# Attention kernel: the two heads of a pair placed in the two row halves of TensorE's array

## The edit

Each head has its three terms of 16 rows, the two rows for the maxima among them, in one half of the partitions: even heads from partition 0, odd heads from partition 64. q and k share one tile of the same layout, and no rows of zeros are needed. The matmuls of the two heads of a pair, with 48 or 50 rows each, follow each other directly. The fills come in groups of two, one head in each half, in two banks of the ring; the first of a group waits until both banks are free. The first query tiles hold fewer heads in one bank. The tiles are loaded with 12 DMAs in place of 9 for a chunk, and GpSimd sets all of k's room to one in place of q's to zero.

```diff
-PAIR = 2 * HD
-ROWS = 3 * PAIR
+HALF = P // 2
+ROWS = 3 * HD
 ROWSM = ROWS + 2
+TERMS = ((0, 0), (0, 1), (1, 0))
 VW = 32
 JU = sum(CT * (c + 1) for c in range(QC))
 STEPS_BEFORE = [sum(CT * (a + 1) for a in range(c)) for c in range(QC + 1)]
 LEAD = 22
-QK_LOADS, V_LOADS = 9 * 16, 16
+QK_LOADS, V_LOADS = 12 * 16, 16
...
-        self.q = sbuf(nc, ctx, f"q_sb{b}", [P, UH, S], F32R)
-        self.k = sbuf(nc, ctx, f"k_sb{b}", [P, PAIRS, S], F32R)
+        self.qk = sbuf(nc, ctx, f"qk_sb{b}", [P, 2, PAIRS, S], F32R)
         self.v = sbuf(nc, ctx, f"v_sb{b}", [P, KT, UH, VW])
         self.loaded = [ctx.enter_context(nc.semaphore(f"loaded{b}_{c}")) for c in range(QC)]
         self.v_loaded = [ctx.enter_context(nc.semaphore(f"v_loaded{b}_{c}")) for c in range(QC)]
 
+    def q(self, h, rows, toks):
+        at = HALF * (h % 2)
+        return self.qk[at:at + rows, 0, h // 2, toks]
+
+    def k(self, h, rows, toks):
+        at = HALF * (h % 2)
+        return self.qk[at:at + rows, 1, h // 2, toks]
+
+    def max_rows(self, h, toks):
+        at = HALF * (h % 2) + ROWS
+        return self.qk[at:at + 2, 0, h // 2, toks]
+
     def load(self, sp, qk_scratch, v_scratch, g, c):
 
         b, here = self.b, slice(c * CH, (c + 1) * CH)
         toks = slice(b * S + c * CH, b * S + (c + 1) * CH)
-        for r in range(3):
-            for at, part in ((0, (0, 0, 1)[r]), (D, (0, 1, 0)[r])):
-                rows = qk_scratch[part, bass.ds(g * (UH * HD) + at, UH * HD), toks]
-                if at:
-                    sp.dma_start(self.k[PAIR * r:PAIR * (r + 1), :, here].bitcast(F32),
-                                 rows.rearrange("(pair r) t -> r pair t", r=PAIR)).then_inc(self.loaded[c], 16)
-                else:
-                    rows = rows.rearrange("(pair e r) t -> e r pair t", e=2, r=HD)
-                    for e in range(2):
-                        row = PAIR * r + HD * e
-                        sp.dma_start(self.q[row:row + HD, e:UH:2, here].bitcast(F32), rows[e]).then_inc(self.loaded[c], 16)
+        for r, term in enumerate(TERMS):
+            for x, part in enumerate(term):
+                rows = qk_scratch[part, bass.ds(x * D + g * (UH * HD), UH * HD), toks].rearrange(
+                    "(pair e r) t -> e r pair t", e=2, r=HD)
+                for e in range(2):
+                    row = HALF * e + HD * r
+                    sp.dma_start(self.qk[row:row + HD, x, :, here].bitcast(F32), rows[e]).then_inc(self.loaded[c], 16)
...
-            for n in range(2):
-                inverse_deviation(n)
-                for h in range(2 * n, 2 * n + 2):
-                    pool.memset(unit0.q[0:ROWS, h].bitcast(F32), 0.0).then_inc(q_zero, 1)
+            inverse_deviation(0)
+            pool.memset(unit0.qk[:, 1].bitcast(F32), 1.0).then_inc(k_ones, 1)
...
-        events = []
+        groups = []
         for t in range(CT):
-            events += [("scores", c, t, (h,), x) for h in range(UH) for x in range(c)]
-
-            n = {0: UH, 1: 2 if c else 1}.get(t, 1)
-            events += [("scores", c, t, tuple(range(h, h + n)), c) for h in range(0, UH, n)]
-        at = [len(events) * i // (CT * (c + 1)) for i in range(CT * (c + 1) + 1)]
-        steps += [events[lo:hi] for lo, hi in zip(at, at[1:])]
+            groups += [[("scores", c, t, (h + e,), x) for e in range(2)] for x in range(c) for h in range(0, UH, 2)]
+            if c and t < 2:
+                groups.append([("scores", c, t, (e, e + 2), c) for e in range(2)])
+            else:
+                groups += [[("scores", c, t, (h + e,), c) for e in range(2)] for h in range(0, UH, 2)]
+        at = [len(groups) * i // (CT * (c + 1)) for i in range(CT * (c + 1) + 1)]
+        steps += [groups[lo:hi] for lo, hi in zip(at, at[1:])]
...
-        now = [] if last and u else [(u, e) for e in maxima[a]]
+        now = [] if last and u else [[(u, e) for e in group] for group in maxima[a]]
...
-                    sp.dma_start(ops[b].q[ROWS:ROWSM, h, c * CH:(c + 1) * CH].bitcast(F32),
+                    sp.dma_start(ops[b].max_rows(h, slice(c * CH, (c + 1) * CH)).bitcast(F32),
...
-            pool.memset(ops[1].q[0:ROWS].bitcast(F32), 0.0).then_inc(q_zero, 1)
-            pool.wait_ge(q_zero, 1)
-            pool.memset(ops[1].k[ROWS:ROWSM].bitcast(F32), 1.0).then_inc(k_ones, 1)
+            pool.memset(ops[1].qk[:, 1].bitcast(F32), 1.0).then_inc(k_ones, 1)
...
-                        dve.tensor_reduce(part_max[:, c % 2, heads[0]:heads[-1] + 1, t, x],
+                        dve.tensor_reduce(part_max[:, c % 2, heads[0]:heads[-1] + 1:UH // len(heads), t, x],
...
-            def fill(u, b, event, k, start):
+            def fill(u, b, event, k, start, ahead=0):
 
                 kind, c = event[0], event[1]
                 bank = ring[k % RING]
-                if not (isinstance(start, int) and start < RING):
-                    pe.wait_ge(ring_free, start - (RING - 1))
+                if not (isinstance(start, int) and start + ahead < RING):
+                    pe.wait_ge(ring_free, start + (ahead + 1 - RING))
                 if kind == "scores":
                     _, _, t, heads, x = event
-                    q, keys = ops[b].q, ops[b].k
                     q_at = c * CH + t * P
                     n = P * (t + 1) if x == c else CH
                     for e, h in enumerate(heads):
-                        mm = pe.matmul(bank[:, e * n:(e + 1) * n], q[0:ROWS, h, q_at:q_at + P],
-                                       keys[0:ROWS, h // 2, x * CH:x * CH + n], start=(e == 0), stop=True,
+                        mm = pe.matmul(bank[:, e * n:(e + 1) * n], ops[b].q(h, ROWS, slice(q_at, q_at + P)),
+                                       ops[b].k(h, ROWS, slice(x * CH, x * CH + n)), start=(e == 0), stop=True,
                                        skip_group_check=True)
...
-                    mm = pe.matmul(score_ps[pair][:, e, lo:CH], ops[b].k[0:ROWSM, pair, jj * P:(jj + 1) * P],
-                                   ops[b].q[0:ROWSM, 2 * pair + e, c * CH + lo:(c + 1) * CH], start=True, stop=True)
+                    mm = pe.matmul(score_ps[pair][:, e, lo:CH], ops[b].k(2 * pair + e, ROWSM, slice(jj * P, (jj + 1) * P)),
+                                   ops[b].q(2 * pair + e, ROWSM, slice(c * CH + lo, (c + 1) * CH)), start=True, stop=True)
                 mm.then_inc(scores_full, 1)
...
-                for unit, event in now:
-                    fill(0, 0, event, k, k)
-                    k += 1
-
+                for group in now:
+                    for e, (unit, event) in enumerate(group):
+                        fill(0, 0, event, k, k, len(group) - 1 - e)
+                        k += 1
...
-                def fills(events):
+                def fills(groups):
                     nonlocal k
-                    for unit, event in events:
-                        fill(s + unit, b ^ (unit == 1), event, slot_base(first) + k, ring_start(s) + k)
-                        k += 1
+                    for group in groups:
+                        for e, (unit, event) in enumerate(group):
+                            fill(s + unit, b ^ (unit == 1), event, slot_base(first) + k, ring_start(s) + k, len(group) - 1 - e)
+                            k += 1
 
                 for j, ((c, jj), now) in enumerate(zip(ORDER, ring_events(first, last))):
                     ahead, a = divmod(j + LEAD, JU)
                     scores(s, b, c, jj, 0)
                     fills(now[0:1])
                     scores(s, b, c, jj, 1)
-                    fills(now[1:3])
+                    fills(now[1:2])
                     if len(pending) > LAG:
                         weigh(*pending.pop(0))
-                    fills(now[3:])
+                    fills(now[2:])
```

More of the change, by code:

```diff
@@ L139, in project @@
         xT_lo = sbuf(nc, ctx, "xT_lo", [P, 2, KD, CH], F32R)
-        qk_now = [unit1.q[:, 2 * b:2 * b + 2, :].rearrange("p x (m t) -> p x m t", m=QKT) for b in range(2)]
+        qk_now = [unit1.qk[:, b].rearrange("p x (m t) -> p x m t", m=QKT) for b in range(2)]
         qk_hi, qk_lo = [[qk_now[b][:, part] for b in range(2)] for part in range(2)]
@@ L156, in project @@
         mask_zero, mask_made, rounded = sem("mask_zero"), sem("mask_made"), sem("rounded")
-        q_zero, k_ones, v_zero, v_ones = sem("q_zero0"), sem("k_ones0"), sem("v_zero0"), sem("v_ones0")
+        k_ones, v_zero, v_ones = sem("k_ones0"), sem("v_zero0"), sem("v_ones0")
         block = ctx.enter_context(nc.Block())
@@ L197, in _ @@
                 sp.wait_ge(v_stored[b], QC // 2 * 16 + FREE)
-            sp.wait_ge(q_zero, UH)
             sp.wait_ge(k_ones, 1)
@@ L226, in _ @@
             pool.wait_ge(mask_made, 1)
-            for n in range(2):
-                inverse_deviation(n)
-                for h in range(2 * n, 2 * n + 2):
-                    pool.memset(unit0.q[0:ROWS, h].bitcast(F32), 0.0).then_inc(q_zero, 1)
+            inverse_deviation(0)
```

(31 more changed lines are left out.)

## What the kernel has to compute

```python
def attn(x):                                   # causal
    q, k, v = split(x @ W_exp + b_exp)         # 16 heads of 16
    scores = einsum('bhqd,bhkd->bhqk', q, k) * 16 ** -0.5
    scores = scores * mask - 1e10 * (1 - mask)
    return merge(softmax(scores) @ v) @ W_comp + b_comp
x = x + attn(layernorm(x))
h = layernorm(x)
x = x + (silu(h @ (w_gate / 127).T) * (h @ (w_up / 127).T)) @ (w_down / 127).T
```

## Baseline

| | |
|---|---|
| time, median of 3 runs | 1348.35 us (1347.86 to 1356.4) |
| span of the profiled execution | 1343.1 us |
| TensorE matmul busy | 1266.8 us (94%) |
| VectorE busy | 981.9 us (73%) |
| ScalarE busy | 694.3 us (52%) |
| GpSimd busy | 189.6 us (14%) |
| mean granted TensorE clock, share of full speed | 0.970 |

### Profiler output for the unedited kernel

How to read it: one execution, slowest core, us unless ns; L and a number is a source line. 1 busy time by engine, 2 the same in 40 slices (tenths; PEclk the granted TensorE clock), 3 DMA queues, 4 the chain that set the end, 5 groups by cost and what they waited for, 6 DMA issues and landing times. The chain is left out here.

```text
span 1343.1 us, 24119 instructions
## 1 busy us (share of the span) xinstructions
PE 1266.8 (94%) x7352; PEld 805.0 (60%) x7352; DVE 981.9 (73%) x2036; ACT 694.3 (52%) x882; POOL 189.6 (14%) x327
## 2 busy tenths in 40 slices
PE   3996899999999999999999999999999969999998
PEld 2884555555555555555555555555554358888887
DVE  6875988788888877888887788888784045665553
ACT  2331456656656664665665566566657723333332
POOL 4101430010010001001000100100110021211100
PEclk9996899999999997999999799999999979999999
DMA  2799133024005103300410320040000121111100
GB/s 74 284 304 281 17 60 60 6 52 72 6 9 91 32 2 61 65 6 15 93 22 3 64 61 6 21 94 16 2 9 6 42 72 47 47 47 47 47 16 32
DMA packets 134254, 76.90 MB, mean 57 GB/s; under 512 B 89600, under 2 KB 113152, under 8 KB 134144
## 3 DMA queue, kind: packets, MB, share of 16 engines
q1 hardware_dynamic: 134144, 75.53, 22.1%
HBM read 45.62 MB, written 29.36 MB: 56 GB/s over the span
## 5 line engine op out<-in xcount | busy, mean ns | idle before, releaser
L610 ACT ACTIVATE probs<-score_ps 128x1024 f32<-128x1024 f32 (+3 forms) x640 | 543.2, 894 | 344.6 <-PE score_ps L718 343.0
L640 DVE TENSOR_REDUCE part_max<-ring 128x1 f32<-128x512 f32 (+2 forms) x848 | 550.0, 686 | 102.6 <-PE ring L696 63.6
L696 PE MATMUL ring<-k_sb,q_sb 96*128 96x512 f32 (+3 forms) x1280 | 444.2, 401 | 18.8 <-PEq L123 11.9
L718 PE MATMUL score_ps<-q_sb,k_sb 98*128 98x512 f32 (+3 forms) x1280 | 380.9, 381 | 5.8 <-issue 5.5
L696 PEld LDWEIGHTS ring<-k_sb,q_sb 96*128 96x128 f32 x1280 | 240.5, 195 | 186.7 <-DVE part_max L640 99.3
L738 PE MATMUL out_ps<-probs,v_sb 128*32 128x512 f32 (+3 forms) x2560 | 302.6, 546 | 1.1 <-POOL probs L569 1.1
L718 PEld LDWEIGHTS score_ps<-q_sb,k_sb 98*128 98x128 f32 x1280 | 227.9, 193 | 120.3 <-ACT probs L610 67.5
L569 POOL TENSOR_SCALAR_AFFINE_SELECT probs<-probs 128x256 f32<-128x256 f32 x256 | 103.4, 408 | 793.5 <-ACT probs L610 790.7
L636 DVE CUSTOM_DVE_ANT_0 unread<-ring,mask 128x384 bf16<-128x384 f32 (+2 forms) x288 | 164.2, 599 | 44.0 <-PE ring L696 40.7
L738 PEld LDWEIGHTS out_ps<-probs,v_sb 128*32 128x32 f32 x2560 | 50.8, 108 | 104.0 <-issue 72.6
L959 ACT ACTIVATE silu<-g_ps 128x512 f32<-128x512 f32 x48 | 28.6, 596 | 114.0 <-PE u_ps L1094 114.0
(11 more groups left out here) (105 smaller groups left out, 1212.0 us busy)
## 6 DMA issues: line engine op xcount, KB each, us to landing
qk_scratch<-q_sb SPq DMA_DIRECT2D x32, 512.0 KB, 5.2
q_sb<-qk_scratch SPq DMA_DIRECT2D x192, 64.0 KB, 2.7
k_sb<-qk_scratch SPq DMA_DIRECT2D x96, 128.0 KB, 2.9
xt<-in_L_attn_x SPq DMA_DIRECT2D x8, 512.0 KB, 3.7
v_scratch<-v_sb SPq DMA_DIRECT2D x8, 512.0 KB, 5.9
v_sb<-v_scratch SPq DMA_DIRECT2D x32, 128.0 KB, 3.4
ctx_scratch<-ctx_out SPq DMA_DIRECT2D x32, 128.0 KB, 2.0
ctx_now<-ctx_scratch SPq DMA_DIRECT2D x8, 512.0 KB, 3.9
```

Source lines behind the costliest of these rows:

```text
L610: act.activation(probs[:, n % PRING, :, lo:CH], score_ps[pair][:, :, lo:CH], ACT.Exp, scale=SCALE).then_inc(probs_done, 1)
L640: dve.tensor_reduce(part_max[:, c % 2, heads[0]:heads[-1] + 1, t, x], bank[:, 0:len(heads) * n].rearrange("p (h q) -> p h q", q=n), AX.X, ...
L696: mm = pe.matmul(bank[:, e * n:(e + 1) * n], q[0:ROWS, h, q_at:q_at + P], keys[0:ROWS, h // 2, x * CH:x * CH + n], start=(e == 0), stop=Tr ...
L718: mm = pe.matmul(score_ps[pair][:, e, lo:CH], ops[b].k[0:ROWSM, pair, jj * P:(jj + 1) * P], ops[b].q[0:ROWSM, 2 * pair + e, c * CH + lo:(c ...
```

## A guess before measuring

TensorE bounds the attention stage, then VectorE: of 720 us, 592 busy, 10 for added reductions and 45 of new idle time leave a 73 us gain. Predicted 1275 us, range 1238 to 1322 us.

## Measured

Change in run time: +7.4%.

| | before | after |
|---|---|---|
| time, median | 1349.0 us | 1450.0 us |
| ratio, 95% interval | | 1.074 (1.0685 to 1.0796) |
| span of the profiled execution | 1343.1 us | 1448.8 us |
| TensorE matmul busy | 1266.8 us | 1236.3 us |
| VectorE busy | 981.9 us | 981.8 us |

A forecast was written before the change was run, and what follows sets the result against it.

The forecast's parts named there:

- TensorE bounds the stage, and after the change VectorE does: Attention stage, 180 to 900 us: TensorE busy 713.7 of 720 us; afterwards VectorE's four reductions, 2.69 us a step, limit.
- Two heads in two row halves run at once, so TensorE needs 2.0 us a step: Attention step: eight score and maxima blocks cost about four slots, 0.95 + 1.07 = 2.0 us of TensorE, before 2.9 us.
- The wait for two free banks leaves VectorE idle for 0.17 us in a step, 45 us in all: Writing of pairs in the attention stage: 0.17 us of new VectorE idle time in some 260 steps, 45 us.
- the sum: Attention stage gain: 720 us less VectorE's 592 busy, 10 for added reductions and 45 for new idle time: 73 us.
- the whole gain of 0.28 us a step that was forecast: Attention stage: the forecast gain, 73 us in all, expressed per step.
- The clock was taken to stay at 2.4 GHz: Attention step: TensorE reckoned at 0.23 us a block and 1.07 us for value products throughout; no term for the clock.
- The way to the slower side: Attention stage: halves do not overlap, a block still takes 0.23 us; about 1390 us; chance of over 1% slower 0.10.
- Its other term, 0.15 us a step: Attention step, in the slower case of about 1390 us: waiting for two free banks adds about 0.15 us.
- Added reductions, memsets and loads: First query tiles: six more reductions a unit, about 10 us in seven units; smaller memsets and different loads off the path.

## Review

### Why the prediction was wrong

The main cause: the change regroups the maxima blocks ("fills") that share a ring of three PSUM banks with VectorE, and this takes away all that the side-by-side matmuls save, and more. TensorE works through its instructions in order. After the change it writes fills two at a time, waits until two of the three banks are free, and has all four fills of a step ahead of the value products, where one stood behind them before. So it stands idle behind VectorE, for 83 us out of 600 us in the attention stage (none before the change). In the same stretch its granted clock is 1.2 GHz for about 28% of the time (4% before), and there the value products of a step take it 1.93 us in place of 1.07. With the wait for two banks alone undone the kernel took 1371.5 us in place of 1450.0; with the old places of the fills as well, 1321.4 us, against 1349.0 us before the change. From there to the changed kernel that is 50 us for the places, give or take 10, for that kernel's executions lie between 1309.7 and 1331.1 us, and 79 us for the wait. The two were undone in this order alone; the old places with the wait kept were not run.

Point by point:

- **TensorE bounds the stage, and after the change VectorE does.** Half right. TensorE was busy for 99% of the stage before. But after the change VectorE is not full: it works for 449 of 600 us, less than before (492). With the old places and waits it works for 508, and TensorE for 580. The Trainium skill, page "TensorEngine Tiling (Array Packing)", section "PSUM Bottleneck", warns that emptying PSUM may become the bottleneck once tiling has made TensorE four times as fast. The trace agrees in part: the 83 us that TensorE stands idle are all waits for VectorE's reductions, yet VectorE has idle time as well.
- **Two heads in two row halves run at once, so TensorE needs 2.0 us a step.** The overlap is right: at the full clock pairs of 512 columns followed each other at 0.23 us, which was the price of one. The 2.0 us are too few: the pairs next to the value products took 0.34 and 0.43 us in place of 0.23, and in the mean TensorE was busy for 2.33 us of a step at the full clock.
- **The wait for two free banks leaves VectorE idle for 0.17 us in a step, 45 us in all, and the rest of its old idle time is gained.** This is the step that failed. From 300 to 900 us VectorE was idle for 151 of 600 us, and for 108 before the change, where the sum left it 45 us idle in a stage of 647. In a step at the full clock that is 0.48 us in the mean, no less than before. The sum reckoned how long VectorE would be without work, but not that TensorE waits too: 0.55 us in a full step, ahead of 1.0 us of value products. Steps at the full clock in both kernels took 2.80 us before and 2.78 us after: the whole gain of 0.28 us a step that was forecast is gone. That the products stand behind the wait is not the cause by itself: with the products ahead of the second fills and the wait for two banks kept, the kernel took 1463.1 us. With the old places and waits the steps at the full clock take 2.57 us where they took 2.83 us. Over 280 steps that would be 73 us, as much as the sum forecast, but by luck: the sum has 45 us for a wait that this kernel does not have, and without them it would be 118 us.
- **The clock was taken to stay at 2.4 GHz.** This was left out altogether, and with no gain left at the full clock it makes the loss. A quarter of the steps, 75 of 280, ran partly or wholly at 1.2 GHz and took 4.33 us. For the 68 of them that had the full clock before, that is 296.8 in place of 200.8 us; the part ahead of the first step, at 0.50 in place of 0.93 from 130 to 180 us, adds 13.6 us. That the clock is a cause was shown by giving TensorE more to do: with the scores of the second pair written three times over, in the time where it waited, the kernel took 1408.6 us in place of 1450.0 and the clock rose from 0.867 to 0.934.
- **The way to the slower side was that the halves do not overlap.** That did not happen. Its other term, 0.15 us a step for the wait for two banks, is about 40 us; the wait cost 79.
- **Added reductions, memsets and loads.** Small, as said: VectorE's busy time is the same, 981.8 and 981.9 us.

What stays open: even with the old places and waits the clock is 0.918, against 0.970 before, though TensorE waits for VectorE only 9 us in 600. Its 33 of 280 steps below the full clock, and 10 us ahead of the first step, keep it from those 73 us. So waits for VectorE are not all that goes with the lower clock. With both heads of a pair in one half, the old places and each fill waiting for its own bank, the clock was lower still, 0.878 to 0.894 in three of four executions (1375.2 us in the median), and TensorE waited as little, 9 us, in the fourth, which was profiled. The kernel before with its 96 rows and the new places kept 0.972, with 4 us of such waits (1377.6 us). Both would fit a clock that is lower with matmuls on 48 of 128 rows, or with matmuls that overlap; neither was separated from short gaps, for the kernels with both heads of a pair in one half still overlapped scores of one pair with fills of the other. Nor was it settled why the wait for two banks costs as much as it does when steps at the full clock hardly differ with and without it (2.78 and 2.75 us); the trace shows that the steps below the full clock fall from 75 to 41.

### What to carry to other kernels

When a change makes the bounding engine faster, ask where in its own order it will now wait, and what stands behind that wait: here a group of four writes ahead of independent work, on a ring of three buffers, gave back all that was saved. Let each write wait for its own buffer alone (79 us here), and put independent work between the writes (50 us more); with the wait for two buffers kept, moving the independent work ahead of the second writes brought nothing. And reckon TensorE's time at both clocks: once it is no longer full, part of the stage can run at half speed, as it did for about 28% of this stretch, so that the sum at the full clock is a best case.

### What the runs showed of the hardware

- TensorE's granted clock fell although no wait for VectorE was longer than 0.8 us: 147 such waits, 83.4 us in all, lay in the 600 us in which the mean clock was 0.86. Before the change there were none, and it was 0.98. There the clock fell twice in 600 us, each time in or just behind an idle gap of 2.7 or 2.8 us; after the change it fell 16 times, 14 of them without a gap above 0.9 us.
- The clock can be lower almost without such waits: 0.918 where TensorE waited for VectorE 9 us in 600 (two halves, old places, each fill waiting for its own bank), against 0.970 before the change.
- More matmuls can make a kernel faster: 1280 more, all repeats, took it from 1450.0 to 1408.6 us. With each fill waiting for its own bank alone the same 1280 brought nothing (1375.6 against 1371.5 us).
- Matmuls in different row halves overlap whatever lines they come from: a score block in one half and a maxima block in the other started within 0.01 us of each other.
